# Attention with a gated expert layer on one core: the combination's matmuls in mid-step, table products two steps earlier, zero fills between projection chunks, the last context handed over on the chip

### What does this kernel compute?

```python
# x: (2, 2048, 256); 16 heads of 16; MAX_REL 128; 8 experts of width 1024
def attention(q, Wq, bq, Wk, bk, Wv, bv, Wo, bo, rel_table):
    Q, K, V = (split_heads(q @ W + b) for W, b in ((Wq, bq), (Wk, bk), (Wv, bv)))
    scores = einsum('bhid,bhjd->bhij', Q, K) / sqrt(16)
    rel_idx = clip(pos[None, :] - pos[:, None] + 128, 0, 256)
    scores = scores + einsum('bhid,ijd->bhij', Q, rel_table[rel_idx])
    ctx = einsum('bhij,bhjd->bhid', softmax(scores), V)
    return merge_heads(ctx) @ Wo + bo

def ffn(x, w1, b1, w2, b2, wr, br):                 # x: (4096, 256)
    probs = softmax(x @ wr + br)
    top_p, top_i = top_k(probs, 2)
    gate = top_p[:, 0] / (top_p[:, 0] + top_p[:, 1])
    return gate * (gelu(x @ w1[e] + b1[e]) @ w2[e] + b2[e])   # e = top_i[:, 0], row by row

x = x + attention(layernorm(x), ...)
x = x + ffn(layernorm(x), ...)
```

### What was edited?

- The matmul of the mixed-in work (`mixed`) stands after the products and before the second half of the scores, where it stood at the end of the step; its readers on ScalarE and VectorE read it in the same step, before the second half, and the table product of that step waits for the reader.
- Table products lead the scores by `LR = T + 13` steps, where they led by `T + 11`. The guard takes the two outer columns from the copy that GpSimd made, so that the table's tile is free when that copy is made.
- Zero fills of `xs` and of the pads of `near` are issued by SyncE after each of the first chunks' stores, with the constant rows of `kl` and `kr`; GpSimd issued the fills at the start, SyncE the rows.
- The query rows and the left key rows of a unit have semaphores of their own and are loaded in two steps.
- The denominators are stored by head, and `sel` is permuted to suit. The last unit's context and denominators go from SBUF to SBUF; the other heads' are loaded in the unit's seventh step.
- In the last part the normalised rows and their transposes go to tiles of their own (`xnl`, `xntl`, in the exponentials' buffers); all transposes come first, then all logits.

```diff
@@ project, SyncE
-                sp.wait_ge(flat_done, 2)
-                for tiles, lo in ((kl, 0), (kr, 2)):
-                    for tile in tiles:
-                        ... (four loads of constant rows a tile)
+                def guard_rows(tile, lo):
+                    ... (the same four loads)
+                def empty_slots(t):
+                    sp.dma_start(hbm["xs"][t * 8 * P:(t + 1) * 8 * P].rearrange("(p t) e -> p (t e)", p=P), zeros[:]).then_inc(zeros_stored, 16)
+                def empty_pads(t):
+                    sp.dma_start(near[:, 8 * t:8 * t + 8, DW:PITCH], zeros[:, 0:8 * pads].rearrange("p (x c) -> p x c", c=pads)).then_inc(zeros_stored, 16)
                 for c in range(NC_):
...
+                    if c == 0:
+                        sp.wait_ge(zeros_done, 1)
+                        sp.wait_ge(flat_done, 2)
+                    if c < 5:
+                        guard_rows((kl + kr)[c], 0 if c < len(kl) else 2)
+                        empty_slots(c)
+                    if c < 4:
+                        empty_pads(c)
@@ project, GpSimd
-                pool.wait_ge(zeros_done, 1)
-                for t in range(0, SLOTS, 8 * P):
-                    pool.dma_start(hbm["xs"][t:t + 8 * P].rearrange("(p t) e -> p (t e)", p=P), zeros[:]).then_inc(zeros_stored, 16)
-                for t in range(0, 32, 8):
-                    pool.dma_start(near[:, t:t + 8, DW:PITCH], zeros[:, 0:8 * pads].rearrange("p (x c) -> p x c", c=pads)).then_inc(zeros_stored, 16)
@@ attend
-        LM, LR = T + 6, T + 11
+        LM, LR = T + 6, T + 13
+        normal_of = lambda n: (x[:] if n < last[0] else xnl)[:, n % GT]
@@ attend, SyncE
+                def last_context(u):
+                    sp.wait_ge(os_done, u + 1)
+                    wait_apart(sp, done["ct"], last[0], tick_sp)
+                    for s in range(2):
+                        for x_ in range(2):
+                            g0, h = 32 * (2 * s + x_), head_of(u, s)
+                            sp.dma_start(den[GT * h + 4 * x_:GT * h + 4 * x_ + 4],
+                                         os[u % 2][g0 + D:g0 + D + 1].rearrange("a (t c) -> a t c", c=P)).then_inc(cx_in, 16)
+                    ... (and the four blocks of cx in the same way)
-                            load_context(k - 1)
+                            load_context(k - 1, H)
+                        if t == 6 and u == UNITS - 1:
+                            load_context(GROUPS - 1, H - 2)
@@ attend, TensorE: table
                     if w >= 9 and w % 8 == 1:
                         pe.wait_ge(low, w // 8)
+                    elif mixing(g)[0]:
+                        mixture_read(g)
                     else:
-                        side_free(g - 1)
+                        sem_wait(pe, tab_out, r)
@@ attend, TensorE: mixed
-                    sem_wait(pe, tab_out, min(g + LR + 1, UNITS * T))
-                    side_free(g - 1)
+                    pe.wait_ge(tab_out, min(g + LR, UNITS * T))
+                    wait_apart(pe, low, (g + LM - 1) // 8, tick_pe)
+                    if mixing(g - 1)[0]:
+                        mixture_read(g - 1)
@@ attend, TensorE: a step
                     if main:
                         products(g - 1)
+                    if main == PAIRS * T:
+                        pe.wait_ge(consts_in, 64)
+                    mixed(g)
...
                     if rel is not None:
                         table(g, rel)
-                    if main == PAIRS * T:
-                        pe.wait_ge(consts_in, 64)
-                    mixed(g)
@@ attend, TensorE: the last part
                 for n in last:
-                    if n - 1 in last:
-                        route_logits(n - 1, bank(n - 1))
                     turn_normal(n, bank(n))
-                route_logits(last[-1], bank(last[-1]))
+                for n in last:
+                    route_logits(n, bank(n))
@@ attend, ScalarE: table
-                        sem_wait(act, guard_done, hb - 1)
+                        if hb >= 2:
+                            act.wait_ge(edge_done, 2 * hb - 2)
+                            act.wait_ge(tree_done, TREE * (hb - 2) + 3)
@@ attend, ScalarE and VectorE: the readers in a step
-                    kind, n = mixing(g - 1)
+                    kind, n = mixing(g)
@@ attend, VectorE: guard
-                    dve.tensor_tensor(lmax[:, b], tmax[:, b], left, ALU.add).then_inc(lmax_done, 1)
+                    dve.wait_ge(edge_done, 2 * hb + 2)
+                    dve.tensor_tensor(lmax[:, b], tmax[:, b], out[:, :, 0], ALU.add).then_inc(lmax_done, 1)
@@ attend, VectorE: normal
-                        dve.wait_ge(x1_stored, 16 * (n // GT) + 16)
+                        if n < last[0]:
+                            dve.wait_ge(x1_stored, 16 * (n // GT) + 16)
+                        else:
+                            dve.wait_ge(summed, UNITS * T)
```

More of the change, by code:

```diff
@@ L151, in _ @@
                 wide = lambda src, n: src.rearrange("r (a c) -> r a c", a=1).to_broadcast([src.shape[0], n // (2 * P), 2 * P])
-                sp.wait_ge(flat_done, 2)
-                for tiles, lo in ((kl, 0), (kr, 2)):
-                    for tile in tiles:
[L155 to L158, removed]
+                near = hbm["near"].rearrange("u t s p c -> (u t s) p c").rearrange("x p c -> p x c")
+                pads = PITCH - DW
+                def guard_rows(tile, lo):
+                    for s in range(2):
+                        r0 = 64 * s + PR
+                        sp.dma_start(tile[r0 + lo:r0 + lo + 4].rearrange("r (a c) -> r a c", c=2 * P), wide(flat16[:], S)).then_inc(fixed_in, 16)
+                        sp.dma_start(tile[r0 + 4 - 2 * lo:r0 + 6 - 2 * lo].rearrange("r (a c) -> r a c", c=2 * P), wide(zero16[:], S)).then_inc(fixed_in, 16)
+                def empty_slots(t):
+                    sp.dma_start(hbm["xs"][t * 8 * P:(t + 1) * 8 * P].rearrange("(p t) e -> p (t e)", p=P), zeros[:]).then_inc(zeros_stored, 16)
+                def empty_pads(t):
+                    sp.dma_start(near[:, 8 * t:8 * t + 8, DW:PITCH], zeros[:, 0:8 * pads].rearrange("p (x c) -> p x c", c=pads)).then_inc(zeros_stored, 16)
                 for c in range(NC_):
@@ L174, in _ @@
                 sp.wait_ge(fixed_in, 16 * 4 * (len(kl) + len(kr)))
+                sp.wait_ge(zeros_stored, 16 * (SLOTS // (8 * P) + 4))
             @block.gpsimd
@@ L188, in _ @@
                 pool.memset(zeros[:], 0.0).then_inc(zeros_done, 1)
-                pool.wait_ge(zeros_done, 1)
-                for t in range(0, SLOTS, 8 * P):
-                    pool.dma_start(hbm["xs"][t:t + 8 * P].rearrange("(p t) e -> p (t e)", p=P), zeros[:]).then_inc(zeros_stored, 16)
-                pads = PITCH - DW
-                near = hbm["near"].rearrange("u t s p c -> (u t s) p c").rearrange("x p c -> p x c")
-                for t in range(0, 32, 8):
-                    pool.dma_start(near[:, t:t + 8, DW:PITCH], zeros[:, 0:8 * pads].rearrange("p (x c) -> p x c", c=pads)).then_inc(zeros_stored, 16)
                 pool.memset(values[:, :, :, D:D + 1], 1.0).then_inc(init_done, 1)
@@ L201, in _ @@
                 pool.wait_ge(sel_done, 1)
-                pool.affine_select(out=sel[:], in_=sel[:], compare_op=ALU.not_equal, fill=1.0, base=0,
-                                   pattern=[[-1, P], [0, D]], channel_multiplier=1).then_inc(sel_done, 1)
+                by_head = sel[:].rearrange("p (y h) d -> p y h d", h=H)
+                pool.affine_select(out=by_head, in_=by_head, compare_op=ALU.not_equal, fill=1.0, base=0,
+                                   pattern=[[-1, GT], [-GT, H], [0, D]], channel_multiplier=1).then_inc(sel_done, 1)
                 pool.wait_ge(rel_done, 8)
@@ L210, in _ @@
                 pool.wait_ge(sel_done, 2)
-                pool.wait_ge(zeros_stored, 16 * (SLOTS // (8 * P) + 4))
             @block.scalar
@@ L344, in scratch @@
         "ctx": dram("ctx_rows", [GROUPS, H, D, GT * P], fp32),
-        "den": dram("den_rows", [GROUPS, GT, H, P], fp32),
+        "den": dram("den_rows", [GROUPS, H, GT, P], fp32),
         "wh": dram("w_high", [2, P, NE, 2 * FI], fp16),
@@ L413, in attend @@
         xnt = sb("c_xnt", [P, 2, 2, P])
+        xntl = pb[1][:].rearrange("p x s c -> p (x s c)").rearrange("p (y m t) -> p y m t", m=2, t=P)
         ring = [ps(f"a_ring{i}", [P, 2, WIN]) for i in range(3)]
@@ L418, in attend @@
         consts_in, eps_done = sem("a_consts_in"), sem("a_eps_done")
-        pair_in, kr_in = [sem(f"a_pair_in{i}") for i in range(QB)], [sem(f"a_kr_in{i}") for i in range(KB)]
+        q_in, kl_in = ([sem(f"a_{n}_in{i}") for i in range(QB)] for n in ("q", "kl"))
+        kr_in = [sem(f"a_kr_in{i}") for i in range(KB)]
         bias_in, guards_in, ctx_stored = ([sem(f"a_{n}{i}") for i in range(2)] for n in ("bias_in", "guards_in", "ctx_stored"))
@@ L431, in attend @@
         tick_sp, tick_pe, tick_v = sem("a_tick_sp"), sem("a_tick_pe"), sem("a_tick_v")
```

(97 more changed lines are left out.)

1 line of the change is left out of this document (removed).

### What does the profiler show before the change?

One profiled execution on the slowest core, in us unless ns is written; L12 is line 12 of the kernel. 1 busy time (PEld: TensorE's weight loads), 2 busy tenths in 40 slices (PEclk: granted clock), 3 DMA queues, 4 the chain that ended last, 5 costly groups with the idle time before them and its releaser, 6 DMA issues. The chain is left out here.

```text
span 2498.2 us, 42726 instructions
## 1 busy us (share of the span) xinstructions
PE 1969.3 (79%) x14355; PEld 804.6 (32%) x14356; DVE 1584.0 (63%) x2015; ACT 1402.8 (56%) x2094; POOL 1184.8 (47%) x906
## 2 busy tenths in 40 slices
PE   5958888888888878888888888888888750799990
PEld 3502222222222222222222222222222230677770
DVE  4578787877767676787776778877677221233332
ACT  2227776767665655776666667666666720333330
POOL 3068786677765655655444445644444205000005
PEclk9959999999999988999998999999999975899995
DMA  7365656557544544554444445444444219211106
GB/s 221 121 182 184 192 179 198 167 165 215 173 138 143 173 150 141 181 177 152 132 125 142 131 142 151 147 126 123 143 139 132 69 54 384 71 34 34 34 30 206
DMA packets 321815, 362.37 MB, mean 145 GB/s; under 512 B 36076, under 2 KB 291692, under 8 KB 320876
## 3 DMA queue, kind: packets, MB, share of 16 engines
q1 hardware_dynamic: 316988, 344.35, 44.2%
q0 software_dynamic: 4656, 15.84, 1.9%
HBM read 199.56 MB, written 160.19 MB: 144 GB/s over the span
## 5 line engine op out<-in xcount | busy, mean ns | idle before, releaser
L902 DVE TENSOR_REDUCE a_top<-a_ring 128x2 f32<-128x1024 f32 x1024 | 1238.4, 1222 | 403.0 <-PE a_ring L717 387.0
L839 ACT ACTIVATE a_p<-a_ring 128x1024 f32<-128x1024 f32 x1024 | 1048.2, 1026 | 536.6 <-PE a_ring L706 531.0
L729 PE MATMUL a_o<-a_p,values 128*17 128x512 f32 x4096 | 562.5, 622 | 22.3 <-ACT a_p L839 15.2
L717 PE MATMUL a_ring<-kl,q 48*128 48x512 f16 x2048 | 417.2, 403 | 116.1 <-ACT a_p L839 101.2
L655 POOL TENSOR_TENSOR a_tree<-a_tab 128x1024 f32<-128x1024 f32 x64 | 151.9, 2373 | 715.3 <-ACT a_tab L848 715.3
L657 POOL TENSOR_SCALAR a_tree<-a_tree 128x1024 f32<-128x1024 f32 (+2 forms) x192 | 326.0, 1698 | 16.8
L848 ACT ACTIVATE a_tab<-a_side 128x385 f32<-128x385 f32 x512 | 249.7, 488 | 51.3 <-PE a_side L743 50.8
L706 PE MATMUL a_ring<-q,kl 54*128 54x512 f16 (+3 forms) x1280 | 240.2, 363 | 36.2 <-DVE a_top L902 36.2
L706 PE MATMUL a_ring<-q,kr 54*128 54x512 f16 (+3 forms) x1152 | 236.0, 360 | 19.1 <-DVE a_top L902 18.9
L700 PE MATMUL a_ring<-ident,a_bias 128*128 128x128 f32 x1472 | 248.3, 295 | 2.1 <-DVE a_top L902 2.1
L700 PEld LDWEIGHTS a_ring<-ident,a_bias 128*128 128x128 f32 x1472 | 165.2, 147 | 208.1 <-issue 152.1
(11 more groups left out here) (182 smaller groups left out, 1951.6 us busy)
## 6 DMA issues: line engine op xcount, KB each, us to landing
near_bias<-a_tab SPq DMA_DIRECT2D x256, 383.0 KB, 3.3
a_bias<-near_bias SPq DMA_DIRECT2D x256, 256.0 KB, 2.9
a_bias<-near_bias SPq DMA_DIRECT2D x256, 128.0 KB, 3.0
a_raw<-in_L_ffn_w SPq DMA_DIRECT2D x32, 512.0 KB, 5.1
kl<-k_parts SPq DMA_DIRECT2D x192, 64.0 KB, 2.2
kr<-k_parts SPq DMA_DIRECT2D x192, 64.0 KB, 3.4
w_high<-a_whigh SPq DMA_DIRECT2D x32, 256.0 KB, 2.8
w_low<-a_wlow SPq DMA_DIRECT2D x32, 256.0 KB, 3.6
```

The lines of the kernel that those rows point to most:

```text
L717: mm = pe.matmul(ring[at % 3][:, s], q[i][rows, qt * P:qt * P + P], kl[i][rows, kb * WIN:kb * WIN + WIN], start=True, stop=True)
L729: mm = pe.matmul(o[g0:g0 + VC], values[:, j, head_of(u, s)], pb[g % 2][:, x_, s], start=t == 0, stop=t == T - 1, skip_group_check=True)
L839: act.activation(pb[g % 2][:, x_], ring[at % 3][:], ACT.Exp, scale=1.0 / SC).then_inc(exps, 1)
L902: dve.tensor_reduce(top[:, u % 2, :, vt // 2, 2 * (vt % 2) + x_], ring[at % 3][:], AX.X, ALU.max).then_inc(taken, 1)
```

### How fast was the old version?

| what | value |
|---|---|
| time, median of 3 runs | 2494.43 us (2491.98 to 2501.07) |
| the profiled execution | 2499.91 us, its span 2498.2 us |
| TensorE matmuls busy | 1969.3 us, 79% of the span |
| VectorE busy | 1584.0 us, 63% |
| ScalarE busy | 1402.8 us, 56% |
| GpSimd busy | 1184.8 us, 47% |
| projection, about | 0 to 120 us |
| lead-in of the attention, about | 120 to 210 us |
| attention loop, about | 210 to 2013 us |
| combination of the last 1,024 queries | 2013 to 2062 us |
| routing, experts, gather | 2062 to 2498 us |

### What happened to the run time?

Faster: a run takes 4.6% less time than it did.

The changed kernel takes 2380.68 us (median of 4 runs, 2371.70 to 2386.24) where the kernel before takes 2494.97 us (4 runs): a ratio of 0.9536, with a 95% interval of 0.9495 to 0.9576.

The account below looks back on a forecast made before the run. No engine is full; the loop is bound by a chain: last exponential, products, second scores, next exponential. Terms -58 (loop), -8 (start), -14 (end), +2 (lead-in) sum to -78, near 2416 us; predicted 2418 us, range 2385 to 2452.

Parts of the forecast that it names:

- one costs about 1.1 us more than a plain step: Attention loop: a step with a mixed-in matmul takes about 1.1 us longer than a plain step of 3.33 us.
- 0.6 us of each 1.1 as won: Attention loop: moving the mixed-in matmul to mid-step wins 0.6 us in each of 96 steps, 58 us.
- It could lessen or cause clashes, I count zero.: Longer table lead: clashes between GpSimd and the guard on VectorE might become fewer or more; counted as zero.
- Start, forecast -8 and +2: Before the loop: matmuls start some 8 us earlier without zero fills; two more lead-in steps cost 2 us.
- End, forecast -14: After the loop: denominators' wait about 5 us less, store wait of 2.85 gone, pipelined transposes and logits about 6.
- The rival, a table product held up by the reader of the mixed-in matmul: Attention loop: table product waits for a reader behind a 1.2 us reduction, 115 us against 100 of old waits; slower 0.03.
- The second half of that rival: Attention loop: the longer lead brings GpSimd's weight split onto 32 guards at 2 us; slower kernel 0.03.

### Why the time fell by 114 us and not by 78

**Main cause.** TensorE no longer stands behind ScalarE's copy of the table. With nothing changed but the mixed-in matmul's place (after the products, its readers in the same step) the kernel took 2388.6 us against 2500.2 before, and the loop 1708.8 us against 1817.8. The forecast named this cause rightly and sized it too small: it counted 96 steps at 0.6 us, 58 us. The loop became 86.8 us shorter instead of those 58, and the time outside it 27.0 us instead of 20.

**The step that failed: "one costs about 1.1 us more than a plain step", and "0.6 us of each 1.1 as won".** The plain step of 3.33 us was a mean over 200 us that also held guard clashes and stretches at half clock. Undisturbed units of 16 steps without mixed-in work take 50.1 us, 3.13 a step; with six matmuls of the first two kinds (denominators and output projection) they took 59.5 before. So one cost 1.57 us, not 1.1. (The window from which the 1.1 came also holds 18 of them and not 20.) In the new place the same unit takes 55.2 us, 0.72 won per matmul. With the other two kinds the six steps of a unit became 4.7 us shorter together, 0.78 each; single ones fell from 3.78 to 3.18 and from 4.57 to 3.36. Measured as a whole, with clashes between the guards and GpSimd made rare by earlier weight loads, the place is worth 77.7 us, or 0.81 for each of 96. The share of the extra cost that is won, about half, was as forecast; the cost was too small.

**The clock.** The forecast left it out. The trace's clock records show 28 stretches at half clock (1.2 of 2.4 GHz) in the loop before, 143 us together; 15 and 99 us after; 12 and 68 us with the place alone. Most of those that vanished lie in units with mixed-in work. Behind one pair of 1.12 us stalls the products took 1.91 us instead of 1.05, behind another pair 1.05, so a pair alone does not decide it. TensorE's busy time in the loop fell from 1526 to 1504 us with the same instructions. How much of the 77.7 us is the clock was not separated (the two kernels that give it have 99 and 65 us at half clock); what undisturbed steps gained accounts for about 72 (48 matmuls at 0.72 and 48 at 0.78).

**"It could lessen or cause clashes, I count zero."** This term was two large ones. With the place alone the guard's small VectorE operations that took over 0.4 us, mostly where they fell on GpSimd's split of the expert weights (scaling, cast, subtraction), went from 22 to 14 of 128. The place alone brought 109 us in the loop, 31 more than the 77.7 it is worth where clashes are rare. The fewer clashes are the most likely source of these 31 us, which was not tested by itself: six units with mixed-in work and the split became 54 us shorter, six with mixed-in work alone 30. The longer lead then undid it; 24 of the 128 are long in the changed kernel. It let the split start as soon as its weights landed, 2.5 us ahead of the guard in one case, and the small operations lasted until GpSimd's cast or subtraction ended, 0.96 and 1.88 us instead of 0.17. With the lead alone set back to T + 11 the changed kernel took 2352.7 us, 28 less; with the lead kept and the weights loaded two steps earlier it took 2357.9, 23 less (20 by the ratios to the kernel before). The change as made therefore leaves some 20 to 28 us behind. Step by step the loops add up: 109.0 us less by the place alone, 10.9 less by the rest of the change without the lead, 33.1 more by the lead, 86.8 less in all. In the kernel before, the lead alone does nothing (2501.9 us, ratio 0.9997 to 1.0047). The likely reason is that its guards clashed with the split anyway: 22 of the 128 operations are long with either lead.

**Start, forecast -8 and +2, measured -13.4.** Without the zero fills the weights' wait of 7.0 us is gone and the first matmul starts at 15.9 us instead of 25.7. The two more lead-in steps cost nothing: from the first matmul to the first exponential it is 163.7 us, 167.3 before. The first table product waits 5.9 us for the query rows, where it waited 9.2 for the rows of the left keys.

**End, forecast -14, measured -14.3.** The hand-over from SBUF to SBUF shortened the wait for the denominators from 12.63 to 8.28 us (5 were forecast), the 2.85 us behind the store went, and the rest, 7.1 us (6 were forecast), fits transposes and logits now running as two rows of eight.

**The rival, a table product held up by the reader of the mixed-in matmul.** It did not come: TensorE's matmuls have no wait for those readers among those of the loop (its weight loads, which run ahead, waited 26 us for them). The reader found its engine free: in all 96 cases it started within 0.11 us of the matmul's end. The second half of that rival, a split that falls on the guards, is what happened, and it cost 24 us or more instead of the 64 named. (The rival's terms add up to 2551 us and with half of both prices to 2512, not 2552 and 2515.)

### What carries over to other kernels?

Where one PSUM tile serves two kinds of work in a step, put the second kind where the first one's copy is long over, and not behind its matmul; here the stall was 1.1 us, and taking it away was worth 0.8 us each. Size such a step against undisturbed repetitions of the same step and not against a window's mean. A longer lead for one engine is not always free slack: ask which operation it lets start earlier, and what stands beside it at that time; here it moved GpSimd's cast and subtraction onto VectorE's guard, and the engine that waited in the end was TensorE.

### What did the runs show of the hardware?

- A VectorE operation on 8 columns with two SBUF inputs, 0.17 us alone, lasted until GpSimd's running cast or subtraction of 1,024 columns ended. All 11 of the guard's last operations that started under the subtraction after the change took 1.88 to 2.10 us.
- Under GpSimd's fp32 scaling of the weights (2.77 us) the same operations were held only in its first part: those that started in its first 0.9 us ended 1.05 to 1.10 us after its start (54 of 55 in the eight traces), and all 231 that started later took their usual 0.17 to 0.18 us.
- Behind two stalls of 1.1 us in successive steps the granted clock was 0.5 in one unit, and the plain step there took 4.60 us where it takes 3.18 in an undisturbed unit, 1.4 us on top of the stalls. Behind the same two stalls in another unit the clock stayed at 1.00.
